# Router logits as extra product columns, and expert rows added to the output by the scatter

**Trace summary.** The page is one execution under the profiler, slowest core; times in us unless marked ns, Lnnn a source line. Parts: engine busy times, 40 slices in busy tenths (PEclk is TensorE's granted clock), DMA queues, the critical chain, the costliest instruction groups (busy, mean ns, idle before and its releaser), DMA issues.

```text
span 1405.3 us, 16085 instructions
## 1 busy us (share of the span) xinstructions
PE 1169.7 (83%) x4905; PEld 699.1 (50%) x4905; DVE 912.1 (65%) x2013; ACT 479.5 (34%) x916; POOL 487.9 (35%) x446
## 2 busy tenths in 40 slices
PE   3899999937777759999998999999898837787883
PEld 1444444514466445555555555555555535455662
DVE  5788887888797777777775777777456543212223
ACT  3544445455444652222222222222322212232232
POOL 4777888964263332000000000000025561422442
PEclk9999999977989989999999999999999968878997
DMA  4311112100000140000560000000001125232215
GB/s 139 112 58 58 58 58 65 51 0 1 1 1 1 44 166 16 23 15 22 194 260 1 15 23 22 15 15 16 8 27 48 41 74 134 74 103 65 75 40 191
DMA packets 60255, 81.87 MB, mean 58 GB/s; under 512 B 8684, under 2 KB 34686, under 8 KB 59681
## 3 DMA queue, kind: packets, MB, share of 16 engines
q1 hardware_dynamic: 55265, 72.54, 16.4%
q0 software_dynamic: 4672, 8.55, 1.9%
q10 hardware_dynamic: 256, 0.03, 0.0%
HBM read 33.77 MB, written 31.99 MB: 47 GB/s over the span
## 4 chain that ended last, share of the span: by engine, by line
PE 45%; issue 6%; DVE 4%; POOL 3%; ACT 2%; DMA 1%; SPq 0%; another core or an unknown queue 0%; POOLq 0%; DVEq 0%; ACTq 0%
PE banks L1683 42%; POOL expert_in_scratch L1104 2%; PE banks L1718 2%; DMA arena<-expert_out_scratch 1%; PE banks L1738 1%; POOL arena L1113 1%; PE banks L1896 0%; DVE arena L2449 0%; DMA arena<-expert_in_scratch 0%; DVE arena L2390 0%; ACT arena L1379 0%; DVE arena L2261 0%; ACT arena L1443 0%; SPq L922 0%
## 5 line engine op out<-in xcount | busy, mean ns | idle before, releaser
L1683 PE MATMUL banks<-arena 128*128 128x128 f32 (+4 forms) x1480 | 398.6, 406 | 37.4 <-issue 22.9
L1683 PEld LDWEIGHTS banks<-arena 128*128 128x128 f32 (+1 forms) x1480 | 207.3, 193 | 123.1 <-issue 91.2
L1556 PE MATMUL banks<-arena,ident 128*128 128x512 f32 x368 | 175.2, 609 | 10.4 <-DVE arena L2030 9.2
L1100 POOL IOTA arena<- 128x32 f32 x1 | 0.2, 216 | 466.6 <-DVE ttt_val_w L2272 466.6
L1132 POOL DMA_INDIRECT expert_out_scratch<-arena x80 | 79.6, 995 | 142.2 <-DVE arena L2467 120.4
L1019 POOL TENSOR_TENSOR arena<-arena 128x512 f32<-128x512 f32 x96 | 112.4, 1197 | 16.9 <-ACT arena L1173 16.9
L1556 PEld LDWEIGHTS banks<-arena,ident 128*128 128x128 f32 x368 | 67.7, 194 | 88.2 <-issue 64.9
L1366 ACT ACTIVATE arena<-banks 128x512 f32<-128x512 f32 x64 | 38.3, 598 | 174.7 <-PE banks L1718 174.7
L2030 DVE TENSOR_TENSOR arena<-arena,banks 128x512 f32<-128x512 f32 x152 | 96.2, 677 | 0.5 <-PE banks L1556 0.5
L1443 ACT ACTIVATE arena<-banks,b_s 128x410 f32<-128x410 f32 (+1 forms) x84 | 49.4, 603 | 101.0 <-PE banks L1683 79.6
L1683 PEld LDWEIGHTS banks<-ttt_proj_w,arena 128*128 128x128 f32 x512 | 67.8, 194 | 31.4 <-issue 28.7
(11 more groups left out here) (348 smaller groups left out, 2131.0 us busy)
## 6 DMA issues: line engine op xcount, KB each, us to landing
arena<-arena SPq DMA_DIRECT2D x64, 224.0 KB
arena<-expert_in_scratch SPq DMA_DIRECT2D x14, 580.5 KB
expert_in_scratch<-arena SPq DMA_DIRECT2D x4, 1225.5 KB
expert_in_scratch<-arena SPq DMA_DIRECT2D x5, 967.5 KB
arena<-kT_scratch SPq DMA_DIRECT2D x16, 256.0 KB, 2.6
arena<-k_scratch SPq DMA_DIRECT2D x16, 256.0 KB, 2.7
arena<-in_L_ffn_W_dram SPq DMA_DIRECT2D x16, 256.0 KB
arena<-expert_out_scratch SPq DMA_DIRECT2D x8, 512.0 KB, 7.0
```

Source lines behind the costliest of these rows:

```text
L1556: m = nc.tensor.matmul(bank[ACC[b % 2]][:], ident[:], src, start=first, stop=last)
L1683: return nc.tensor.matmul(out_, lhsT, rhs, start=start, stop=stop)
```

**Timings so far.**

| | us |
|---|---|
| median of 3 runs (lowest, highest) | 1405.41 (1404.46, 1405.52) |
| the profiled execution, its own time | 1407.44 |
| its span in the trace | 1405.3 |
| TensorE matmul busy | 1169.7 (83%) |
| VectorE busy | 912.1 (65%) |
| ScalarE busy | 479.5 (34%) |
| GpSimd busy | 487.9 (35%) |
| mean granted TensorE clock | 0.933 of full |

**Reference program.**

```python
x = x + _L1_attn_ref(_layernorm(x), ...)   # qkv = x @ qkv_w + qkv_b ; ... ; o = h_q @ proj @ proj_w + proj_b
x = x + _L1_ffn_ref(_layernorm(x), ...)

def _L1_ffn_ref(x, Wg, bg, W1, b1, W2, b2):
    logits = xt @ Wg + bg
    probs = softmax(logits)
    gate_vals, exp_idx = top_k(probs, 2)
    gate_vals = gate_vals / sum(gate_vals)
    capacity = ceil(1.2 * T * 2 / 8)
    pos = ...                      # rank of this choice among those of its expert
    keep = pos < capacity
    buf[eidx, pos] += xk           # rows gathered by expert
    h = gelu(buf @ W1 + b1)
    ye = h @ W2 + b2
    out = sum over the two choices of ye[eidx, pos] * (gv * keep)
```

**Modification.** The router weights, with their column means taken off, become eight more columns of the qkv product (which sees the tokens before the output product is added) and, multiplied by the folded projection, eight more columns of the output product. The logits are then the sum of the two, times the reciprocal root of the variance. The two gates come from one power of e, and travel with the token row to the expert (rows are 131 wide instead of 129). X is stored into the output before the experts; ScalarE multiplies an expert's rows by their gates, and the scatter adds them to the output in DRAM. Before the first row of an expert is scattered, all scatters of earlier experts are waited for. The diff, cut:

```diff
 @block.sync
+            def store_x(q):
+                sp.wait_ge(x3_ready.sem, x3_ready.at((q + 1) * NB // NQ))
+                sl = slice(q * NB // NQ, (q + 1) * NB // NQ)
+                sp.dma_start(o_v[:, sl, :], XB[:, sl, :]).then_inc(stored.sem, stored.unit)
+            for q in range(NQ - 1):
+                store_x(q)
...
             load_w(0, 0)
             load_w(1, 1)
+            store_x(NQ - 1)
...
-            for q in range(NQ):
-                for k in range(TOPK):
-                    sp.dma_start(Y[:, k]..., y_v[k][:, sl, :]).then_inc(y_in[q].sem, y_in[q].unit)
-            for q in range(NQ):
-                sp.wait_ge(out_lot.sem, out_lot.at(q + 1))
-                sp.dma_start(o_v[:, sl, :], XB[:, sl, :]).then_inc(stored.sem, stored.unit)
 @block.gpsimd
+            pool.tensor_tensor(out=std[:], in0=ve[:], in1=rstd[:], op=ALU.mult)
+            pool.tensor_tensor(out=router_x[:], in0=VN[:, :, D:], in1=std..., op=ALU.mult)
+            pool.tensor_tensor(out=router_x[:], in0=router_x[:], in1=router_b..., op=ALU.add)
...
             for g in range(1, NB + 2):
                 if g <= NB:
                     pool.wait_ge(rt["ve"].sem, rt["ve"].at(g))
-                    pool.tensor_tensor(out=gs[:, 4, :], in0=gs[:, 3, :], in1=minus_half[:], op=ALU.pow)
+                if g >= 2:
+                    pool.wait_ge(rt["apart"].sem, rt["apart"].at(g - 1))
+                if g >= 3:
+                    pool.wait_ge(rt["gated"].sem, rt["gated"].at(3 * (g - 2)))
+                pool.tensor_tensor(out=powers[:, 2, lo:hi], in0=powers[:, 0, lo:hi], in1=powers[:, 1, lo:hi], op=ALU.pow)
                 if g >= 3:
                     for a in range((g - 2) * GA - LATE, (g - 2) * GA):
                         scatter(a)
                 if g >= 2:
+                    pool.wait_ge(rt["gated"].sem, rt["gated"].at(3 * (g - 1)))
+                    pool.wait_ge(rt["xn"].sem, rt["xn"].at(g - 1))
                     pool.wait_ge(rt["put"].sem, rt["put"].at(g - 1))
                     for a in range((g - 2) * GA, (g - 1) * GA - LATE):
                         scatter(a)
...
+            pool.wait_ge(stored.sem, stored.at(NQ))
             with pool.Fori(0, NE // 2) as i:
                 for s in range(2):
+                    for b in range(2):
+                        pool.wait_ge(yo_put[b].sem, yo_put[b].at(issued(i, s, b)))
                     for q in range(3):
-                        pool.wait_ge(ex["y"].sem, ex["y"].at(6 * i + 3 * s + q + 1))
+                        pool.wait_ge(y_scaled.sem, y_scaled.at(6 * i + 3 * s + q + 1))
                         for j in range(4 * q, min(4 * q + 4, CT)):
                             pool.indirect_dma_start(
-                                out=y_dram, ..., bounds_check=TOPK * T - 1, oob_is_err=False)
+                                out=out_rows_dram, ..., bounds_check=T - 1, oob_is_err=False, compute_op=ALU.add)
 @block.scalar
+                if r == 0:
+                    act.wait_ge(fold_mm.sem, fold_mm.at(1))
+                    nc.scalar.activation(junk[:, 0:2 * P], bank[7][:, 0:2 * P], ACT.Copy)
+                    act.wait_ge(fold_mm.sem, fold_mm.at(2))
+                    nc.scalar.activation(w_proj[:, D:], ...)
+                    nc.scalar.activation(router_b[:], ...)
...
-            def transposed_tokens(g): ...
+            def scaled_rows(e, s, q):
+                b = (q + s) % 2
+                act.wait_ge(ex["y"].sem, ex["y"].at(3 * e + q + 1))
+                for j in range(4 * q, min(4 * q + 4, CT)):
+                    r = P if j < CT - 1 else CL
+                    ins = nc.scalar.activation(yo[0:r, b, j % 4, :], yo[0:r, b, j % 4, :], ACT.Copy, scale=y_gate[0:r, s, j:j + 1])
+                ins.then_inc(y_scaled.sem, y_scaled.unit)
...
             def expert(e, s):
                 ...
+                for q in range(3):
+                    scaled_rows(e, s, q)
 # last expert: piece 0 after activation 6 of 12, pieces 1 and 2 behind the last
 @block.tensor
-                        nc.tensor.matmul(bank[2 + j][:, 0:3 * D], xT5[...], w_qkv[:], start=True, stop=True)
+                        nc.tensor.matmul(bank[2 + j][:, 0:3 * D + NE], xT5[...], w_qkv[:], start=True, stop=True)
...
             def fwd_out(g, s):
                 pe.wait_ge(f_hr.sem, f_hr.at((g + 1) * HC))
                 if g:
-                    pe.wait_ge(rt["xT"].sem, rt["xT"].at(g))
+                    pe.wait_ge(x3_ready.sem, x3_ready.at(g))
+                    pe.wait_ge(rt["raw"].sem, rt["raw"].at(g))
+                if g >= 2:
+                    pe.wait_ge(rt["place"].sem, rt["place"].at(PS * (g - 2) + 1))
                 for j in range(TPB):
                     for c in range(HC):
-                        t = mm(bank[6][:, j * P:(j + 1) * P], f_h[...], PW[:, c, :], start=c == 0, stop=c == HC - 1)
+                        t = mm(quarter[:, j, 0:D + NE], f_h[...], PW[:, c, :], start=c == 0, stop=c == HC - 1)
-            def transpose_tokens(g): ...
-            def router_logits(g): ...
-            # behind the experts: ident @ Y for half of the tiles, summed in PSUM
 @block.vector
+                TT(X[:, tiles, :], quarter[:, :, 0:D], X[:, tiles, :], ALU.add)
+                TT(GL, quarter[:, :, D:D + NE], router_x[:, tiles, :], ALU.add)
...
+            def gates_of(g):
+                v.tensor_scalar(gg, ratio, 1.0, None, ALU.add)
+                v.reciprocal(first, gg)
+                v.scalar_tensor_tensor(apart, ratio, -1.0, first, ALU.add, ALU.mult)
...
-            # softmax over all tokens and both gates, ten operations behind the last group
...
             def expert(e, i, s, last=False):
+                # y_gate = (gate difference of the row) * second_at + (first gate of the row)
-            def weighted(q): ...
-            def summed(q): ...
```

More of the change, by code:

```diff
@@ L276, in build @@
         QK = view(0, NT, 2 * D)
-        VN = view(2 * T // P * D, NT, D)
-        SQ = view(3 * T // P * D, NT, 2 * D)
-        o5 = 5 * T // P * D
+        NE = L1_ffn_W1.shape[0]
+        VN = view(2 * T // P * D, NT, D + NE)
+        VN_END = 2 * T // P * D + NT * (D + NE)
+        SQ = view(VN_END, NT, 2 * D)
+        o5 = VN_END + 2 * T // P * D
         xs5 = view(o5, 2, L)
@@ L300, in build @@
         assert o5 <= 30000, o5
-        w_qkv = sb("w_qkv", P, 3 * D)
-        b_qkv = sb("b_qkv", P, 3 * D)
+        w_qkv = sb("w_qkv", P, 3 * D + NE)
+        b_qkv = sb("b_qkv", P, 3 * D + NE)
+        w_router = w_qkv[:, 3 * D:]
+        router_sums = cvT_mm.again(NB)
+        router_made = conv_out.again(NB)
+        fold_mm = gates.again(NB * NG)
+        folded = rows_in.again(NB)
+        router_x = sb("router_x", P, NT, NE)
+        router_b = sb("router_b", P, NE)
         q_scale, q_bias, k_scale, k_bias = (sb(n, P, HD) for n in ("q_scale", "q_bias", "k_scale", "k_bias"))
@@ L343, in build @@
         t_sig, t_s, t_u, t_w = (view(4 * L + i * 2 * HID, 2, HID) for i in range(4))
[L344 to L350, removed]
+        hT = view(VN_END, 2, HID)
+        t_da = view(VN_END + 2 * HID, 2, HID)
+        t_db = view(VN_END + 4 * HID, 2, HID)
+        t_h = view(VN_END + 6 * HID, 2, HID)
+        t_dp = view(VN_END + 8 * HID, 2, D)
+        t_dpT = view(VN_END + 8 * HID + 2 * D, 2, D)
+        o7 = VN_END + 8 * HID + 4 * D
         t_m = view(o7, 2, HID)
@@ L409, in build @@
         ROWS = TOPK * REGION
-        RW = D + 1
+        RW = D + 3
         FR, ZR = 19, 15
-        fill = view(25600, FR, RW)
-        zeros = view(25600 + FR * RW, ZR * RW)
+        fill = view(25500, FR, RW)
+        zeros = view(25500 + FR * RW, ZR * RW)
+        assert o7 <= 25500
         XR = view(17000, NT, RW)
-        xrT = view(17000 + NT * RW, 2, L)
-        o9 = 17000 + NT * RW + 2 * L
-        RS, CS, PS = 7, 11, 5
+        o9 = 17000 + NT * RW
+        RS, CS, PS = 7, 12, 5
+        GL = view(o9, TPB, NE)
+        o9 += TPB * NE
         NA = TOPK * NT
@@ L430, in build @@
         ROW = view(o9, 12, NT)
+        gg = view(o9, TPB)
+        o9 += TPB
         g_stats = view(o9 + 12 * NT, TPB, 6)
@@ L463, in build @@
         o10 += 2 * CT
-        y_id = view(o10, 2, CT)
-        o10 += 2 * CT
+        y_part, y_gate = view(o10, 2, CT), view(o10 + 2 * CT, 2, CT)
+        o10 += 4 * CT
         bT = view(o10, CT * P)
@@ L865, in _ @@
                     sp.dma_start(buf_dram[ROWS - rest:, :], fill[0:rest, 0, :]).then_inc(filled.sem, filled.unit)
[L866 to L869, removed]
                     assert rest <= P and n_filled + 1 == N_FILLED
@@ L1122, in _, with issued @@
                 scatter(a)
+            def issued(i, s, b):
+                return YO_FIRST + CT * i + sum(min(4 * y + 4, CT) - 4 * y for y in range(3 * s) if y % 2 == b)
+            pool.wait_ge(stored.sem, stored.at(NQ))
             with pool.Fori(0, NE // 2) as i:
                 for s in range(2):
+                    for b in range(2):
```

(82 more changed lines are left out.)

195 lines of the change are left out of this document (76 added, 119 removed).

**After the run.** The edit saved 0.51% of the run time.

| | us |
|---|---|
| kernel before, median of 11 runs | 1406.16 (1404.37 to 1410.62) |
| changed kernel, median of 11 runs | 1399.90 (1395.38 to 1404.18) |
| ratio, 95% interval | 0.9949 (0.9932 to 0.9966) |
| span of the profiled execution, before and after | 1405.3 and 1398.9 |

A forecast was written before the change was run, and what follows sets the result against it. It took the last expert rows to bound the end, a loop through the output product the router stage, and a new ScalarE wait the experts: 1405.4 - 19 - 18 + 1.5 + 18, about 1388 us, range 1369 to 1410.

The forecast's parts named there:

- 16.5 us less in the router stage: Router stage: opening the tile group's loop gives about 18 us less, the weight folding costs about 1.5 us once.
- 18 more in the expert stage: Expert stage: ScalarE's third-piece wait moves activations about 5 us, 35 us at worst for seven experts; partly hidden, 18 counted.
- 19 less at the end: Kernel end: only the last scatter's landing remains; scatter about 1.3 us later, 2 us allowed for landing, about 19 us less.
- I expect about 13.5 us: Router tile group: 16.2 us falls to about 13.5, above GpSimd's 11.3 us floor; about 18 us less over the groups.
- The weight folding: Folding the router weights: costs about 1.5 us once.
- The strongest way to the other side: Expert stage: no ScalarE wait hidden and accumulating landings 2 us longer, 49 us instead of 18, 1419 us; slower given 0.14.

The follow-up runs named there:

- the router part alone: Kernel before with the change's logits, gates and row layout, but experts' rows scattered plainly, weighted and added at the end as before: 1398.94 us, ratio 0.9930.

**Why the prediction was right in direction and wrong in size.**

**The main cause.** The forecast was 17 us less and the kernel became about 6 us faster (0.9949 of the time before). By parts the forecast was 16.5 us less in the router stage, 18 more in the expert stage and 19 less at the end; the traces show 3.7 less, 9.1 more and 11.8 less. The gain comes from the end, where the scatter adds into the output and nothing has to be loaded, weighted and stored behind it. Two things held the rest back. The router stage gave 3.7 us instead of 16.5, because scatters go on all through its loop and TensorE's results are taken up late meanwhile. And the expert stage pays for ScalarE's new wait: ScalarE weights an expert's third row piece before it starts the next expert's activations, and that piece waits for adding scatters to land. With the weighting moved to VectorE alone, the kernel took 1364.75 us (0.9691 of the kernel before), 36 us less, 5.5 us in each of the six periods from expert 0 to 6. With plain scatters in place of adding ones, the addition left out and the wait kept, it took 0.9776, 24 us less.

**The step that failed: "I expect about 13.5 us" for a router group, 18 us less.** The loop did open, but its period went only from 16.0 to 15.2 us, and over the last five groups, where scatters run throughout, from 16.2 to 16.0. The stage up to its last scatter was 3.7 us shorter in this trace, 4 to 9 us over the six kernels with this router code; with the router part alone the kernel took 0.9930 of the time before, about 10 us less. I took the group for a sum of engine times and thought that GpSimd's scatters only fill GpSimd. They also go with late signals of TensorE: in the last five groups VectorE took up the output product 5.2 to 6.7 us after its start, and 4.0 us when the scatters were put off until after the loop. In that run the period was 13.4 us, the figure that I had forecast for the kernel with its scatters in it. The weight folding, forecast at 1.5 us, showed as 1.6 in this trace, but the other kernels with the same code began the stage from 1.2 us earlier to 2.1 us later than the kernel before, so the traces don't resolve it.

**The end, and the price of adding.** Forecast 19 us less, with the last scatter 1.3 us later already in it. Behind the last scatter 18.8 us were won. But the row of scatters behind the last expert's first piece grew by 7.0 us, so counted as the forecast counts it the end gave 11.8 us. I priced an adding scatter as a plain one on GpSimd and allowed only for its landing. It takes 1.86 us from issue to issue instead of 1.28, which makes the last ten of them 5.8 us longer; weighting the tiles first accounts for the rest. The Trainium skill, page "DMA: Bandwidth & Descriptors", section "SWDGE vs HWDGE vs iDMA", says that accumulation goes only through DMAs issued from GpSimd, whose cores compute the descriptors. The trace agrees as far as it shows it: the cost stands on GpSimd, and its queue had 110 more packets per scatter.

**The expert stage: more was hidden than I counted.** Forecast 18 us more; up to the last expert's first piece it was 9.1 us more. The activations start 6.3 us later on average (13.2 us behind the first piece against 6.9), where I had said 5. In the first six places nearly all of that was hidden, as the prediction said in kind: the twelve activations took 15.6 us before, with waits of up to 3.65 us between them, and 9.9 us now, and a period grew by 0.35 us only. In front of the last expert almost nothing was hidden, and its first piece came another 6.4 us late.

Why there was so much to hide under I had not seen. Plain scatters issued every 1.28 us beside the activations bring those waits. They go when the scatters are farther apart: with the weighting on VectorE and the activations starting early, plain close scatters gave 15.5 us for the twelve and a period of 26.5 us, adding ones (every 1.86 us) 8.0 and 22.4 us, and plain ones with a small operation between them 8.0 and 19.9 us. And they go when the activations start later: plain close scatters with ScalarE's wait gave 9.8 us and a period of 25.6 us. So with plain scatters the wait costs nothing (0.9776 with it, 0.9861 without); with adding ones there are no such waits to hide it under, and it costs 36 us. The change would have gained about 5 us per expert without it. That the 18 us came near the 16.1 us of the whole expert stage is luck: 7.0 of those are the longer row of scatters, which the forecast put at 1.3 us and counted at the end.

**The strongest way to the other side**, 1419 us with no ScalarE wait hidden and landings 2 us slower, was near in what moved: the activations start 6.3 us later. The third piece comes 3.3 us later behind the first, but by the weighting and the longer issue, not by a slower landing. It missed because of seven times 6.3 us, 44 us, only 9.1 us reached the last expert; the rest lay under waits that went away.

**What to carry to other kernels.**

Before work is moved to an engine with idle time, look at what that engine must do next in its own order: ScalarE was 35% busy, and 3.3 us of weighting per expert cost 5.5, because it put a wait for a DMA landing in front of the work that feeds TensorE. When a trace shows waits with no busy engine behind them, see what is being issued meanwhile: in the form with plain scatters and the weighting on VectorE (which leaves the addition out), a useless operation behind each scatter took the time from 1380.89 to 1344.56 us. Read a stage's outcome from points along both timelines; a nearly unchanged period (27.5 and 27.9 us) can be two changes of 6 us against each other. And when a change brings two things at once, try all four combinations: the same wait cost 36 us with adding scatters and nothing with plain ones, so no price of it alone would have told what the pair does.

**What the runs showed of the hardware.**

- Beside indirect scatters of 128 rows of 512 B, issued every 1.28 us, VectorE took up an output product up to 2.7 us later than without them (6.7 against 4.0 us after its start), and ScalarE waited 2 to 3.6 us between activations; at 1.6 us (plain) and 1.86 us (adding) no such delay was seen in the expert stage. Close scatters don't always bring it: where the activations started late, only the last few plain scatters of a row of ten fell beside them, and no wait between them was over 0.85 us. The profile names these waits "remote" or "issue", or puts them down to TensorE. By what way the delay comes stays open: the runs show that it goes with the issue of the scatters and goes away with an operation between them, not whether the time between or the operation itself is what helps. Spacing in the router stage was not tried.
- The adding form costs GpSimd 1.57 us against 0.99, and 110 more packets for at most 128 rows. What it adds to the landing is little: of the 2.4 us by which the third piece comes later than with plain scatters, 2.3 are the issue of the four scatters before it.
- Behind a stand of TensorE of 6.3 us its granted clock was 0.54 of 2.4 GHz for the next 3.6 us, and activations that wait for its products came 1.4 us apart; with TensorE kept busy the clock was 1.00 (1230 to 1240 us of the kernel with the weighting on VectorE) and they came 0.7 us apart.
